# Three counted loops of a transformer kernel written out as straight code

### What is the reference?

```python
# L0: causal attention with 16 heads of 64, beside a linear map with 8-bit operands
xn = layernorm(x)
x = x + causal_attention(xn, W_Q, W_K, W_V, W_O) + linear_fp8(xn, weight, bias)
# L1: full attention with 16 heads of 8, beside a stack of DEPTH = 6 layers
xn = layernorm(x)
def stack(y):
    for i in range(6):
        y = attn_layer(shift_tokens(y), Wqkv[i], q_scale[i], k_scale[i], Wo[i]) + y
        y = ffn_layer(shift_tokens(y), ln_g[i], ln_b[i], W1[i], b1[i], W2[i], b2[i]) + y
    return y
x = x + full_attention(xn, w_qkv, w_out, b_out) + stack(xn)
# attn_layer: 16 heads of 64, l2-normalised and rotated q and k,
# windows of 32 tokens that look at themselves and at the window before
# ffn_layer: layernorm, 128 -> 2*341, a * gelu(gate), 341 -> 128
```

### What was edited?

The loop over cycles in the causal attention, the loop over cycles in the local attention and the loop over the six layers become loops of the program that writes the kernel, so that every cycle and every layer stands in the instruction stream of each engine once for each time that it is done. Cycle numbers and layer numbers are then constants. The loops over steps of the feed-forward part (a body of 4 steps, 7 times in each layer) and the loop of the DMA-issuing engine over tile pairs within a layer stay. The order of the pieces, the buffers and the semaphores stay as they are.

```diff
@@ causal_attention_phase, steps @@
             for c in range(CA_FIRST, CA_LOOP_FROM):
                 cycle(c, c % 2)
-            with eng.Fori(0, (CA_LOOP_TO - CA_LOOP_FROM) // 2) as i:
-                for k in range(CA_LOOP_FROM, CA_LOOP_FROM + 2):
-                    cycle(2 * i + k, k % 2)
-            for c in range(CA_LOOP_TO, CA_LAST + 1):
+            for c in range(CA_LOOP_FROM, CA_LAST + 1):
                 cycle(c, c % 2)
@@ local_phase, attention_steps @@
             for c in range(FIRST_CYCLE, LOOP_FROM):
                 cycle(c, c % 2)
-            with eng.Fori(0, (LOOP_TO - LOOP_FROM) // 4) as i:
-                for k in range(LOOP_FROM, LOOP_FROM + 4):
-                    cycle(4 * i + k, k % 2)
-            for c in range(LOOP_TO, LAST_CYCLE + 1):
+            for c in range(LOOP_FROM, LAST_CYCLE + 1):
                 cycle(c, c % 2)
@@ local_phase, sync @@
-                with sp.Fori(0, DEPTH - 1) as l:
+                for l in range(DEPTH - 1):
                     layer(l, True)
@@ local_phase, gpsimd; the same on tensor, vector and scalar @@
-                with pool.Fori(0, DEPTH) as l:
+                for l in range(DEPTH):
                     attention_steps(pool, l, attention, POOL_ORDER)
```

More of the change, by code:

```diff
@@ L1551, in _ @@
                 pe.wait_ge(loaded, 80)
-                with pe.Fori(0, DEPTH) as l:
+                for l in range(DEPTH):
                     pe.wait_ge(wa_loaded, (l + 1) * 16 * WA_DMAS)
@@ L1655, in ff @@
                         dve.tensor_tensor(at(keep.y_in, sd), ps[:, E_BANK, 0:P], yb[:, par], ALU.add).then_inc(out_done, 1)
-                with dve.Fori(0, DEPTH) as l:
+                for l in range(DEPTH):
                     dve.wait_ge(tables_done, 4 * l + 4)
@@ L1744, in ff @@
                         act.activation(gelu[:, par], gate[:, par], ACT.Gelu).then_inc(gelu_done, 1)
-                with act.Fori(0, DEPTH) as l:
+                for l in range(DEPTH):
                     act.preload_act_table_set("natural_log_exp_and_others")
```

### Where does the old version spend its time?

How to read it: one execution, slowest core, us unless ns; L and a number is a source line. 1 busy time by engine, 2 the same in 40 slices (tenths; PEclk the granted TensorE clock), 3 DMA queues, 4 the chain that set the end, 5 groups by cost and what they waited for, 6 DMA issues and landing times. The chain is left out here.

```text
span 6446.4 us, 231520 instructions
## 1 busy us (share of the span) xinstructions
PE 5614.4 (87%) x85568; PEld 3695.1 (57%) x85568; DVE 4392.2 (68%) x8640; ACT 3401.4 (53%) x6460; POOL 2720.2 (42%) x3781
## 2 busy tenths in 40 slices
PE   4999999965999978898898889888988898988897
PEld 3777777741222236666666656665666666656666
DVE  4555555556888857776777767777776776677776
ACT  2555555532888855553555455544554455545553
POOL 2000000002111136665666566656665665566665
PEclk9999999986999999999999999999999999999999
DMA  0000000000000022221222122222222122212221
GB/s 29 2 2 2 2 2 2 2 3 1 1 1 1 1 69 70 69 66 29 73 66 70 37 66 67 68 54 52 69 71 64 37 71 66 68 35 69 70 67 39
DMA packets 215506, 263.02 MB, mean 41 GB/s; under 512 B 96302, under 2 KB 111660, under 8 KB 213548
## 3 DMA queue, kind: packets, MB, share of 16 engines
q1 hardware_dynamic: 214572, 248.75, 15.1%
HBM read 27.33 MB, written 4.19 MB: 5 GB/s over the span
## 5 line engine op out<-in xcount | busy, mean ns | idle before, releaser
L1378 POOL TENSOR_TENSOR lo_rot<-lo_by_cos,lo_by_sin 128x512 f32<-128x512 f32 x768 | 968.6, 1272 | 477.5 <-DVE lo_by_sin L1597 456.5
L1467 PE MATMUL lo_ps<-lo_wqkv,lo_xT 128*128 128x512 f32 x2304 | 1138.8, 617 | 29.1 <-DVEq L1599 14.6
L1595 DVE TENSOR_TENSOR lo_by_cos<-lo_ps,lo_tables 128x512 f32<-128x512 f32 x768 | 529.1, 689 | 384.6 <-ACT lo_square L1690 259.6
L1404 POOL TENSOR_TENSOR lo_unit<-lo_rot,lo_rnorm 128x1024 f32<-128x1024 f32 x384 | 723.0, 1904 | 15.1
L994 DVE TENSOR_REDUCE fa_row_max<-fa_ps 128x1 f32<-128x512 f32 x1024 | 648.3, 684 | 99.4 <-PE fa_ps L923 90.9
L1725 ACT COPY lo_znT<-lo_ps 128x512 f32<-128x512 f32 x384 | 225.1, 586 | 820.6 <-PE lo_ps L1510 820.6
L1467 PEld LDWEIGHTS lo_ps<-lo_wqkv,lo_xT 128*128 128x128 f32 x2304 | 403.9, 196 | 360.0 <-issue 284.1
L1690 ACT ACTIVATE lo_square<-lo_ps 128x512 f32<-128x512 f32 x768 | 455.7, 593 | 260.0 <-PE lo_ps L1467 175.1
L1028 ACT ACTIVATE fa_prob<-fa_ps 128x1024 f32<-128x1024 f32 x512 | 509.2, 1024 | 118.3 <-PE fa_ps L933 73.4
L1604 DVE TENSOR_REDUCE lo_sumsq<-lo_square 128x8 f32<-128x512 f32 x768 | 491.2, 681 | 93.1 <-DVE lo_by_sin L1597 53.5
L1472 PEld LDWEIGHTS lo_ps<-ident,lo_unit 128*128 128x128 f32 x3072 | 357.7, 141 | 208.7 <-issue 192.2
(11 more groups left out here) (182 smaller groups left out, 11341.5 us busy)
## 6 DMA issues: line engine op xcount, KB each, us to landing
lo_vb<-lo_val SPq DMA_DIRECT2D x1152, 130.0 KB
lo_vb<-lo_val SPq DMA_DIRECT2D x768, 65.0 KB
lo_wqkv<-in_Wqkv SPq DMA_DIRECT2D x6, 1536.0 KB, 7.1
lo_rows<-y_in SPq DMA_DIRECT2D x192, 32.0 KB
lo_rows<-y_in SPq DMA_DIRECT2D x192, 28.0 KB
lo_wo<-in_Wo SPq DMA_DIRECT2D x6, 512.0 KB, 8.8
lo_rows<-y_in SPq DMA_DIRECT2D x192, 3.8 KB
lo_rows<-y_in SPq DMA_DIRECT2D x192, 0.2 KB
```

Source lines behind the costliest of these rows:

```text
L1378: pool.tensor_tensor(rot[:, c].rearrange("p h d -> p (h d)"), by_cos[:, c % 2], by_sin[:, c % 2], ALU.add).then_inc(rot_done[c], 1)
L1404: pool.tensor_tensor(unit[:, a:b].rearrange("p c h d -> p (c h) d"), rot[:, a:b].rearrange("p c h d -> p (c h) d"), rnorm[:, a:b].rearrang ...
L1467: last = pe.matmul(bank_of(piece), xT[par][:], wqkv[:, col:col + 512], start=True, stop=True)
L1595: dve.tensor_tensor(oc, src, table(0, 0, LOC_HD), ALU.mult).then_inc(rot_parts[c], 1)
```

### What were the times without the change?

| | us |
|---|---|
| median of 3 runs | 6439.47 |
| lowest to highest | 6430.16 to 6446.17 |
| profiled execution, its own time | 6448.22 |
| span of the profile | 6446.4 |
| TensorE busy (PE, share of the span) | 5614.4 (87%) |
| VectorE busy (DVE) | 4392.2 (68%) |
| ScalarE busy (ACT) | 3401.4 (53%) |
| GpSimd busy (POOL) | 2720.2 (42%) |
| mean granted TensorE clock | 0.949 of full speed |
| queue of kind "instruction" that moved most | 807 packets, 13.22 MB |

### What happened to the run time?

New time over old: 0.9499, so faster.

The changed kernel takes 6111.52 us (median of 4 runs, 6103.14 to 6121.11) against 6434.82 us for the kernel before: a ratio of 0.9499, with a 95% interval from 0.9474 to 0.9524, or 323 us less. The forecast was 6220 us with a range from 6140 to 6295 us: the direction was right, the gain too small by 103 us.

A forecast was written before the change was run, and what follows sets the result against it. The prediction took TensorE to set the pace: 178 us (local jumps) + 67 us (causal jumps) - 40 us (code shortage) = 205 us, raised to 220 us for constant waits, giving 6220 us, between 6140 and 6295 us.

The forecast's parts named there:

- The jumps of TensorE: TensorE's jumps back to loop heads: 36 in local attention cost 178 us, 14 in causal 67 us, between layers nothing.
- 40 us given back to a shortage of code in straight code: Local attention: a third of the 36 former jumps meet issue idle time amid small matmuls, 12 x 3.37 = 40 us.
- Somewhat more for waits with constant values: Waits whose values become constants: an estimated extra gain that lifts the sum from 205 to 220 us.
- the difference that priced the jump: Local attention: the cycle with the jump, 20.67 us, against a clean cycle, 15.73 us: 4.94 us more.
- The way to the other side: Former local loops: straight code runs short in all 168 cycles, 19.10 us each, 6577 us in all; slower had chance 0.05.

### Why was the prediction right in direction and too small?

**The main cause.** The gain of 323 us came in the main from TensorE's supply of instructions. TensorE's idle time put down to issue fell from 367.0 to 145.2 us, 222 of the 335 us by which the span became shorter; its busy time, for the same matmuls, fell by 111 us, with the mean granted clock at 0.969 instead of 0.949. One round of the local loop is 1276 matmuls and as many weight loads, more than TensorE keeps; at each of the 36 jumps back it idled some 4.8 us until its code was there again. Halving the body, with 78 jumps instead of 36, removed that without straight code: 6133 us instead of 6429 us, 29.7 us of idle time ahead of the first piece of a cycle instead of 176.3 us, and 5.06 MB instead of 13.22 MB on the queue that carries TensorE's code. So it was not the jump that cost, as the forecast read it, but a loop body too long to be held. The causal loop, with 1952 matmuls and weight loads in a round, showed a like price, 14 jumps with 48.0 us of idle time; written out, that stage takes 71 us less.

The Trainium skill, page "Runtime: NRT & Kernel Launch", section "Instruction fetch mechanics", gives TensorE room for 2048 instructions, refilled in blocks of 256, and says that a taken branch to code outside the current window of two pages must fetch it first. The traces agree in part. A body of 2552 matmul and weight load instructions was fetched anew, and one of 1276 was not, which is well over two blocks. But the causal body of 1952, which with its waits and register instructions comes to 2046 in the trace, was fetched anew too: 10 packets of code in a round of 82 us. So what TensorE holds lies between 1276 and 1952 of these instructions here; why the causal body falls outside is not shown. The section says that kernels prefer full unrolling where possible; here the short loop took a layer's local attention to 463.2 us, the straight code to 470.2 us.

**The jumps of TensorE (36 for 178 us in the local attention, 14 for 67 us in the causal, nothing for those between layers): right in size.** With a local body of 8 cycles, 24 jumps fewer gave 123 us beyond the 26 us of another wait that vanished with them: 5.1 us a jump, where the forecast had 4.94 us. (Idle time amid the score matmuls rose by 16 us in that run; with these a jump cost 5.8 us.) The causal attention takes 71 us less, with TensorE's code alone written out as with all of it. From the last tile of a layer to the next layer it is 164 us before and 165 us after. The whole cycle was the right measure, since a jump also leaves slower matmuls behind it. Windows of the kernel before around one jump (us, then busy time and instructions of TensorE, its weight loads, VectorE, ScalarE and GpSimd, the granted clock, the DMA share and GB/s):

```profile
3205.00:3215.00 10.00, 10.00 (x114) 6.77 (x113) 7.68 (x14) 7.25 (x14) 8.51 (x9) 1.00 0.21 48
3221.40:3223.50 2.10, 2.06 (x7) 1.18 (x7) 0.00 (x0) 0.59 (x1) 0.51 (x1) 0.50 0.12 23
```

Ahead of the idle 5.1 us the granted clock is 1.00 (2.4 GHz), in the 2.1 us after them 0.50 (1.2 GHz).

**40 us given back to a shortage of code in straight code: too much.** The forecast let a third of the former jumps meet idle time amid the score matmuls. That idle time was 106.4 us before and 116.1 us after, 10 us more. The places changed: in the loop most of it fell on one cycle of four, in straight code it is spread over all; but it hardly grew with the jumps gone. With TensorE's code alone written out the kernel took 232 us less, where the forecast had 178 + 67 - 40 = 205 us for TensorE: 27 us too few.

**"Somewhat more for waits with constant values", 15 us, and nothing else for the loops of the other engines: the step that failed.** The forecast took TensorE as the pace setter and let the other engines drop out. With all other engines' loops kept, 85 us of the gain were missing (91 us, if each kernel's gain is taken against the kernel before in its own runs). VectorE's loops put back alone cost 63 us, ScalarE's 34 us, GpSimd's 17 us, spread over the cycles. These 15 us for 91, and the 27 us too few for TensorE's own code, are the 103 us by which the forecast was short.

For VectorE the way is seen in part: with its loops TensorE's idle time amid the scores rose from 116.1 to 166.2 us, though TensorE's code and the bytes on its queue were the same. With a local body that TensorE holds, the others in loops or written out made no difference (6133 and 6144 us). So the others' loops cost time where TensorE is short of code. For ScalarE and GpSimd the same idle time rose by 7 and 14 us only, so for them the way is not shown. How the loops of another engine make TensorE's shortage worse is not shown either, nor whether it is their waits, their addresses or their jumps.

**The computed address.** Of TensorE's own constants one can be seen: the row of the mask, computed ahead of each score group, stood behind 27.1 us of idle time before and none after. It lay in the clean cycle as in the one with the jump, so the difference that priced the jump did not hold it, and the sum had nothing for it but the same 15 us.

**The way to the other side did not come.** The forecast's strongest case for a slower kernel was that straight code runs short in every cycle as badly as in the worst one, 19.10 us a cycle and 6577 us in all. Straight code did run short all along the stage, but by 0.6 us a tile on average (116.1 us in 192 tiles); the mean cycle in the middle of a layer went from 17.29 to 15.51 us.

### What carries over to other kernels?

Idle time put down to issue at the head of a loop body, the same few microseconds every round, can be code that has to be brought in again. Before unrolling, count the instructions of the body, look at how many packets the instruction queue moves in one round, and try a shorter body: that edit alone gave 296 of the 323 us here. A body short enough to be held can serve better than straight code, which still has to be streamed and ran short amid many small matmuls in this kernel. Where an engine is short of code, loops on the other engines are not free even if those engines look idle, so price them by a run and not by their slack.

### What did the hardware show that was not expected?

Straight code is not free of waits: in each tile the score group is 128 small matmuls with 128 weight loads, which take about 1.5 us when the code is held (297.3 us busy in 192 tiles, 12.2 us idle), and they had 116.1 us of idle time in 192 tiles when it was streamed. More jumps cost less than fewer: 78 short rounds left 0.4 us at each, 36 long ones 4.8 us. A body of 1952 matmuls and weight loads was brought in anew every round, one of 1276 was not. And the loops of VectorE, an engine busy for 72% of the span, raised TensorE's idle time amid the scores by 50 us, in a way that the runs do not explain.
